# Attention of a fused transformer block: LayerNorm of x on GpSimd, K cubed by halves with a ScalarE square, a new order of ScalarE's copies, and fewer warming matmuls

**Profile.** One profiled execution on the slowest core, in us unless ns is written; L12 is line 12 of the kernel. 1 busy time (PEld: TensorE's weight loads), 2 busy tenths in 40 slices (PEclk: granted clock), 3 DMA queues, 4 the chain that ended last, 5 costly groups with the idle time before them and its releaser, 6 DMA issues.

```text
span 188.1 us, 3212 instructions; the slowest of 8 cores (186.6 to 188.1 us)
## 1 busy us (share of the span) xinstructions
PE 158.2 (84%) x1037; PEld 122.9 (65%) x1037; DVE 146.9 (78%) x581; ACT 68.7 (37%) x191; POOL 28.2 (15%) x59
## 2 busy tenths in 40 slices
PE   7999989999899998865039882559989999999993
PEld 2656769999799984433013451234579977899993
DVE  2596598667779897988999988999997896637663
ACT  4168334332566640427000046100135543453330
POOL 4244930710200002030000210001100001100000
PEclk9999999999999999999756998797999999999999
DMA  6799100000000000000000000000000000000000
GB/s 93 248 313 307 62 2 0 0 5 0 3 0 2 0 3 0 0 2 0 2 0 0 0 3 0 2 0 0 0 0 5 2 0 5 0 28 3 0 0 28
DMA packets 2817, 5.27 MB, mean 28 GB/s; under 512 B 368, under 2 KB 1648, under 8 KB 2672
## 3 DMA queue, kind: packets, MB, share of 16 engines
q1 hardware_dynamic: 2800, 5.06, 9.2%
HBM read 4.80 MB, written 0.26 MB: 27 GB/s over the span
## 4 chain that ended last, share of the span: by engine, by line
PE 41%; DVE 35%; POOL 7%; issue 7%; DMA 4%; ACT 2%; SPq 1%; POOLq 0%; DVEq 0%
PE down_bank L439 12%; DVE seg_v L1272 8%; DMA rows<-in_rows 4%; DVE warm_u L1262 4%; PE up_a L318 3%; PE up_b L318 3%; PE up_b L319 3%; POOL experts_lo L903 3%; PE up_b L320 3%; PE up_a L319 3%; PE up_a L320 3%; DVE rkv_u L1262 3%; DVE hidden L1191 2%; PE side L462 2%; DVE experts_f L1262 2%
## 5 line engine op out<-in xcount | busy, mean ns | idle before, releaser
L330 PE MATMUL down_bank<-warmer 128*128 128x512 bf16 x128 | 36.4, 431 | 11.0 <-DVE rkv_u L1262 9.7
L439 PE MATMUL down_bank<-down_w,hidden 128*128 128x128 f32 x240 | 32.1, 276 | 0.7 <-DVE hidden L1191 0.4
L330 PEld LDWEIGHTS down_bank<-warmer 128*128 128x128 bf16 x128 | 13.3, 108 | 27.4 <-DVE rkv_u L1262 10.1
L439 PEld LDWEIGHTS down_bank<-down_w,hidden 128*128 128x128 f32 x240 | 29.4, 191 | 1.3 <-issue 1.1
L720 ACT ACTIVATE silu<-up_a 128x256 f32<-128x256 f32 x32 | 12.3, 385 | 23.9 <-PE up_a L320 19.0
L1272 DVE SCALAR_TENSOR_TENSOR seg_v<-warm_u 128x64 f32<-128x64 f32 (+2 forms) x88 | 19.4, 225 | 1.4
L318 PE MATMUL up_a<-x_hi,experts_lo 128*128 128x256 f32 x56 | 18.9, 337 | 1.1 <-DVE hidden L1191 1.1
L318 PE MATMUL up_b<-x_hi,experts_lo 128*128 128x256 f32 x64 | 18.4, 288 | 0.0
L319 PE MATMUL up_b<-x_hi,experts_hi 128*128 128x256 f32 x64 | 18.0, 281 | 0.0
L320 PE MATMUL up_b<-x_lo,experts_hi 128*128 128x256 f32 x64 | 17.9, 280 | 0.0
L1191 DVE TENSOR_TENSOR hidden<-silu,up_a 128x256 f32<-128x256 f32 x32 | 13.3, 417 | 5.2 <-ACT silu L720 5.2
(11 more groups left out here) (242 smaller groups left out, 303.0 us busy)
## 6 DMA issues: line engine op xcount, KB each, us to landing
experts_f<-in_experts SPq DMA_DIRECT2D x4, 512.0 KB, 10.0
down_w<-in_down SPq DMA_DIRECT2D x1, 1024.0 KB, 11.8
x_tok<-in_x SPq DMA_DIRECT2D x1, 256.0 KB, 2.8
attn_w<-in_attn_w SPq DMA_DIRECT2D x1, 256.0 KB, 5.4
rkvo_w<-in_rkvo SPq DMA_DIRECT2D x1, 256.0 KB, 10.2
lif_w<-in_lif_w SPq DMA_DIRECT2D x1, 256.0 KB, 10.6
lif_f<-in_lif_w SPq DMA_DIRECT2D x1, 256.0 KB, 11.7
out_x<-moe_out SPq DMA_DIRECT2D x2, 128.0 KB, 2.0
```

What stands on the lines that cost most here:

```text
L330: mm(bank[:], warmer[:, 0:P], warmer[:], start=True, stop=True)
L439: last = mm(down_bank[:, at * C:(at + 1) * C], hidden[:, e % 2, c, j * P:(j + 1) * P], down_w[:, e, c], start=(c == 0), stop=(c == CHUNKS ...
```

**Old kernel.**

- median of 3 runs: 189.63 us (189.63 to 190.16)
- profiled execution, core 6, the slowest: span 188.1 us
- spans of the eight cores: 186.6 to 188.1 us
- busy: PE, DVE, ACT, POOL: 158.2, 146.9, 68.7, 28.2 us
- granted TensorE clock, 0 to 27 us: 1.00 of full speed
- first use of the loaded x (DVE), of the loaded constants (ACT): 3.59, 4.04 us
- GpSimd's first `rstd` done: 6.33 us
- first matmul of the first expert of A1 (PE): 25.21 us

**Computes.**

```python
def _L0_attn_a_ref(x, w_qkv, w_proj, b_proj, w_dwc, b_dwc):   # H = 16 heads of d = 8
    ...
    q = _norm_last(jax.nn.relu(q) + EPS)
    k = _norm_last(jax.nn.relu(k) + EPS)
    q = _norm_last(q ** FOCUS)                                # FOCUS = 3
    k = _norm_last(k ** FOCUS)
    kv = jnp.einsum('bhnd,bhne->bhde', k, v)
    z = 1.0 / (jnp.einsum('bhnd,bhd->bhn', q, k.sum(axis=2)) + EPS)
    out = jnp.einsum('bhnd,bhde,bhn->bhne', q, kv, z)
    ...
    conv = xp[:, 0:N, :] * w_dwc[:, 0] + xp[:, 1:N + 1, :] * w_dwc[:, 1] + xp[:, 2:N + 2, :] * w_dwc[:, 2] + b_dwc
    out = out + conv
    return jnp.einsum('bnc,oc->bno', out, w_proj) + b_proj
...
x = x + _L0_attn_a_ref(_layernorm(x), ...)
x = x + _L0_ffn_ref(_layernorm(x), ...)
x = x + _L0_attn_b_ref(_layernorm(x), ...)
x = x + _L0_ffn_ref(_layernorm(x), ...)
```

**Change tried.** LayerNorm's subtract and multiply for x go from VectorE to GpSimd. K is projected in two banks, one a half; each half goes through relu on VectorE, a square on ScalarE, and one VectorE operation for (relu + eps) times the square, in place of three operations over all tokens. ScalarE copies V before it takes the relu of Q, makes the taps ahead of all expert copies, and the last two expert copies after the transposed attention. GpSimd subtracts its second group of experts after the two `rstd` of the residual and not before. The warming matmuls go from 9, 13 and 10 to 6, 4 and 7.

```diff
@@ TensorE, attention
                 pe.wait_ge(s.warmer_set, 1)
-                keep_warm(9)
+                keep_warm(6)
                 pe.wait_ge(s.x_loaded, 16)
...
-                def by_token(bank, first, ready):
-                    for j in ALL:
-                        if first == C and j in (0, HT):
-                            pe.wait_ge(of_half[j // HT].mid_done, 1)
+                def by_token(bank, first, tiles):
+                    for j in tiles:
                         last = mm(bank[:, j * C:(j + 1) * C], x_mid[:, j * P:(j + 1) * P], qkv_w[:, first:first + C],
                                   start=True, stop=True)
-                    last.then_inc(ready, 1)
-
-                by_token(wide_banks[0], C, s.k_ps)
+                    return last
+
+                for h in (A, B):
+                    pe.wait_ge(of_half[h].mid_done, 1)
+                    by_token(k_banks[h], C, tiles_of(h)).then_inc(s.k_ps, 1)
                 pe.wait_ge(s.xn_done, 1)
                 transposes(side0, xn, ALL).then_inc(s.xnT_ps, 1)
-                by_token(side1, 2 * C, s.v_ps)
+                by_token(side1, 2 * C, ALL).then_inc(s.v_ps, 1)
                 pe.wait_ge(s.xnT_done, 1)
                 mm(wide_banks[1][:], qkv_w[:, 0:C], xnT[:], start=True, stop=True).then_inc(s.q_ps, 1)
-                keep_warm(13)
+                keep_warm(4)
...
-                keep_warm(10)
+                keep_warm(7)
@@ ScalarE, attention
+                act.wait_ge(s.zeros, 1)
+                for h in (A, B):
+                    act.wait_ge(s.k_relu_done, h + 1)
+                    activation(flat(part(k_square, h)), flat(part(k_relu, h)), ACT.Square, bias=eps[:, 0:1])\
+                        .then_inc(s.k_squared, 1)
                 act.wait_ge(s.xnT_ps, 1)
                 activation(xnT[:], side0[:, 0:N], ACT.Copy).then_inc(s.xnT_done, 1)
-                act.wait_ge(s.q_ps, 1)
-                st.did(activation(flat(q_relu), wide_banks[1][:], ACT.Relu))
-                st.settle()
-                act.wait_ge(s.zeros, 1)
-                activation(flat(q_square), flat(q_relu), ACT.Square, bias=eps[:, 0:1]).then_inc(s.q_squared, 1)
                 act.wait_ge(s.v_ps, 1)
                 act.wait_ge(ln_x.has_rstd[0], 1)
                 for j in ALL:
                     last = activation(v_tok[:, j, 0:C], side1[:, j * C:(j + 1) * C], ACT.Copy, scale=ln_x.rstd[:, j:j + 1])
                 last.then_inc(s.v_copied, 1)
-                for g in range(GROUPS - 2):
-                    split_experts(g)
+                act.wait_ge(s.q_ps, 1)
+                st.did(activation(flat(q_relu), wide_banks[1][:], ACT.Relu))
+                st.settle()
+                activation(flat(q_square), flat(q_relu), ACT.Square, bias=eps[:, 0:1]).then_inc(s.q_squared, 1)
                 activation(bias_w[:], ones[:], ACT.Copy, scale=cols[:, DWB:DWB + 1])
                 for tap, w in enumerate((cols[:, DW:DW + 1], centre_w[:, 0:1], cols[:, DW + 2:DW + 3])):
                     last = activation(tap_w[:, tap], proj_w, ACT.Copy, scale=w)
                 last.then_inc(s.taps_done, 1)
-                split_experts(GROUPS - 2)
-                act.wait_ge(s.gate_loaded, 16)
-                activation(gate_hi[:], gate_f[:], ACT.Copy).then_inc(s.gate_split, 1)
+                for g in range(GROUPS - 2):
+                    split_experts(g)
                 for h, bank in ((A, wide_banks[0]), (B, wide_banks[2])):
                     ...
-                split_experts(GROUPS - 1)
+                act.wait_ge(s.gate_loaded, 16)
+                activation(gate_hi[:], gate_f[:], ACT.Copy).then_inc(s.gate_split, 1)
+                for g in (GROUPS - 2, GROUPS - 1):
+                    split_experts(g)
@@ GpSimd
             rstd(ln_x, ALL)
+            pool.wait_ge(ln_x.has_rstd[0], 1)
+            for j in ALL:
+                last = g.tensor_scalar(xn[:, j], x_tok[:, j], ln_x.mv[:, j, 0:1], ln_x.rstd[:, j:j + 1],
+                                       ALU.subtract, ALU.mult)
+            last.then_inc(s.xn_done, 1)
             pool.wait_ge(s.rows_loaded, 16)
...
-            for n in (1, 2):
-                lo_experts(n)
+            lo_experts(1)
             pool.wait_ge(s.gate_split, 1)
             g.tensor_tensor(gate_lo[:], gate_f[:], gate_hi[:].bitcast(fp32), ALU.subtract).then_inc(s.gate_split, 1)
             for h in (A, B):
                 rstd(ln_res[0], tiles_of(h), h)
+            lo_experts(2)
@@ VectorE, attention
-                normalise(ln_x, lambda j: xn[:, j], lambda j: x_tok[:, j], ALL, s.xn_done)
-
-
-                dve.wait_ge(s.k_ps, 1)
-                for j in ALL:
-                    ins = v.tensor_scalar(k_relu[:, j], wide_banks[0][:, j * C:(j + 1) * C], ln_x.rstd[:, j:j + 1], 0.0,
-                                          ALU.mult, ALU.max)
+                dve.wait_ge(ln_x.has_rstd[0], 1)
+                for h in (A, B):
+                    dve.wait_ge(s.k_ps, h + 1)
+                    for j in tiles_of(h):
+                        ins = v.tensor_scalar(k_relu[:, j], k_banks[h][:, j * C:(j + 1) * C], ln_x.rstd[:, j:j + 1], 0.0,
+                                              ALU.mult, ALU.max)
+                    ins.then_inc(s.k_relu_done, 1)
+                for h in (A, B):
+                    dve.wait_ge(s.k_squared, h + 1)
+                    ins = v.scalar_tensor_tensor(flat(part(k_cube, h)), flat(part(k_relu, h)), ATT_EPS,
+                                                 flat(part(k_square, h)), ALU.add, ALU.mult)
                 st.did(ins)
-                st.settle()
-                st.did(v.tensor_scalar(flat(k_tok), flat(k_relu), ATT_EPS, None, ALU.add))
-                st.settle()
-                st.did(v.tensor_tensor(flat(k_cube), flat(k_tok), flat(k_tok), ALU.mult))
-                st.settle()
-                st.did(v.tensor_tensor(flat(k_cube), flat(k_cube), flat(k_tok), ALU.mult))
                 st.settle()
                 st.did(v.tensor_reduce(k_sum[:], by_head(k_cube), axis=AX, op=ALU.add))
```

More of the change, by code:

```diff
@@ L113, in build_program @@
         k_relu = sb("k_relu", [P, TILES, C])
-        q_relu, k_tok, v_tok = (sb(n, [P, TILES, C + (n == "v_tok")])
-                                for n in ("q_relu", "k_tok", "v_tok"))
+        q_relu, k_square, v_tok = (sb(n, [P, TILES, C + (n == "v_tok")])
+                                   for n in ("q_relu", "k_square", "v_tok"))
         q_square, q_cube, k_cube = (sb(n, [P, TILES, C]) for n in ("q_square", "q_cube", "k_cube"))
@@ L146, in build_program @@
         comb = sb("comb", [P, TILES, E])
-        z_tok, zT, x1n = xn, xnT, k_tok
+        z_tok, zT, x1n = xn, xnT, k_square
         f_u = experts_f[:, 0:FCH]
@@ L204, in build_program @@
         att_banks = [wide_banks[3], wide_banks[1]]
+        k_banks = [wide_banks[0], wide_banks[2]]
         down_bank = bank("down_bank")
@@ L212, in build_program @@
             warmer_set zeros twice_done xn_done xnT_ps xnT_done centre_done raw_ps mid_ps
-            k_ps q_ps v_ps v_copied k_done q_squared q_done kv_ps att_ps att_done attT_ps
+            k_ps q_ps v_ps v_copied k_relu_done k_squared k_done q_squared q_done kv_ps att_ps att_done attT_ps
             taps_done xb_done gate_split lif2_split
```

**Forecast.** The serial chain of small operations before A1's first expert (25.21 us) was taken as the bound. Gains of 2.3 + 0.3 = 2.6 us, less a little for contention, gave 2.4 us: 187.2 us, range 186.2 to 188.5.

**Outcome.** Slower: a run takes 0.94% more time than it did.

The kernel became slower: 191.59 us, the median of 4 runs (190.82 to 192.17), against 189.63 us for the kernel before, measured with it. The ratio is 1.0094, with a 95% interval of 1.006 to 1.0128. The slowest core decides the time, and the cores drifted apart. Over all runs the mean span of the eight cores rose from 187.5 to 188.6 us, the slowest core's (median) from 188.0 to 189.8 us.

The account below looks back on a forecast made before the run.

Parts of the forecast that it names:

- GpSimd's contention with VectorE: Deduction from the summed gain of 2.6 us for the two engines disturbing each other, called a little, leaving 2.4 us.
- ten free microseconds: The expert group moved behind the residual's rstd on GpSimd has until the fifth expert, about ten microseconds.
- K's part: Relu of K in halves from about 8.2 us, squares on ScalarE overlapping: head sums near 10.3 us, 2.4 us earlier.
- The opening warmers: Start of the kernel: six warmers end near 4.0 us, nine ran to 5.33; only 0.4 us counted, for slower later matmuls.
- GpSimd's share of x: Normalising x on GpSimd at the rate of its x_plus_b rows: about 2.3 us, from 6.33 to about 8.7.
- The Q branch: Ends last before the mask: Q's square at about 12.9 us, cube and mask near 14.1 instead of 16.38, 2.3 us gained.
- GpSimd free in time for the residual's root: With one expert group ahead of the residual's rstd, GpSimd no longer runs past its statistics: 0.2 to 0.4 us more.
- The way to the other side: Fewer warmers before the K-V product lower the clock; product, attention, taps take about twice as long: near 192 us; slower 0.06.

**Why the prediction was wrong.**

The prediction was 187.2 us, 2.4 us faster; the kernel took 191.59 us, 2 us slower, outside the range of 186.2 to 188.5. The main cause is that the change let GpSimd's two subtractions of expert weights (2.36 us each) start just ahead of VectorE operations that read SBUF alone, its own subtraction and half B's normalising, and these were held until GpSimd's ended. With the second of the two subtractions delayed until half B was normalised, and nothing else changed, the kernel took 190.38 us: 1.2 of the 2 us lost. The second cause is TensorE's clock, below.

**The step that failed.** The prediction put GpSimd's contention with VectorE at "a little", 0.2 us, and gave the moved group of experts ten free microseconds. It asked only when that group's result was needed, not what ran on VectorE meanwhile. On the slowest core VectorE's first subtraction took 3.02 us in place of 1.32, and half B's normalising 2.66 in place of 0.60. The trace of before already had the rule in it: GpSimd's first subtraction ended 0.2 us after VectorE's had started, and its second one, caught behind VectorE's, took 3.34 us in place of 2.36. Averaged over the cores of the profiled execution, the mask of the K-V product came 0.77 us earlier, the held subtraction took 0.85 back, GpSimd's earlier `rstd` gave 0.22, and half B's held normalising took 0.92. That leaves the start of the first mixture's half B 0.7 us later. Of the 0.92 us, 0.6 came back when the second subtraction was delayed; the rest stayed, because GpSimd's operation then held a difference of two elements in the router (0.43 us in place of 0.16). The metric lost more than this mean, 2 us, because the slowest core decides it and the cold opening below made three cores slower than the others.

The Trainium skill, "SBUF — State Buffer", section "SBUF: two separate sides", calls the port pair that VectorE and GpSimd share an exclusive lock and not a bandwidth split. Its section "Who interferes with whom" names a VectorE instruction with two SBUF inputs as one that contends with a GpSimd instruction that reads SBUF. The traces agree: two comparisons of 16 elements took 2.12 us in place of 0.26 beside a GpSimd subtraction, while a product with one operand in PSUM kept its 0.42 us.

Which operations were held is narrower than "all operands in SBUF". The subtraction, the comparisons and the difference in the router read two SBUF tensors. Half B's normalising reads one, 128x128 in float32, with two columns, and was held as well (2.40 us for a tile). `MAX8` (0.23 us) and the residual's statistics (0.49 us for two tiles, with or without GpSimd at work) also read SBUF alone, ran inside a GpSimd subtraction, and kept their durations. Over all traces 120 operations of the first kind started inside one of these subtractions and all 120 ended with it or later; of 112 `MAX8` and 80 operations of the statistics none did. The other GpSimd operation matters too: beside its power operation for `rstd`, a two-tensor operation of the recurrent block kept its 0.21 us.

**K's part was right where the clock was up.** The head sums were forecast for 10.3 us; on the five cores that were warm they began between 9.9 and 10.6. On the three others they began at 12.1 to 12.4, where the kernel before had 12.3 on average, so the whole gain was gone there.

**The opening warmers were mis-judged in sign.** The prediction counted 0.4 us of gain for six in place of nine. It had named the other side, longer matmuls at the slow opening rate, and priced it too low. Three of eight cores stayed slow until 9.1 to 10.7 us; their mask ended at 16.0 us on average against 14.8 on the five others, and they have the three longest spans (188.5 to 189.0 us against 187.6 to 188.1). With nine put back alone, all cores began the relu of K between 8.1 and 8.6 us, and the kernel took 190.84 us, 0.75 less than changed. (Those two intervals overlap a little, so the size is less sure than the mechanism: the matmuls of K took 0.61 us for four on all eight cores, against up to 1.06.)

**GpSimd's share of x was too small.** Forecast 2.3 us, measured 3.15: the rate was borrowed from a different operation, a sum of two tensors at 0.58 us a tile, where subtract and multiply by two columns take 0.79. It also began 0.3 us later than forecast, so x was ready at 9.8 us and not at 8.7. Behind x the chain was sized well: Q's square ended 4.3 us later, forecast 4.2. The mask therefore ended at 15.2 us on average, not at 14.1. The Q branch ended last, as forecast, on the five warm cores, 0.5 us behind the K-V product; on the three cold ones the product ended with it or up to 0.2 us later, at a mask of 15.8 to 16.1. The Trainium skill, "GPSIMD Engine Reference", section 4.1, has one-input operations as roughly at line rate on GpSimd; here a tile took 0.79 us against 0.28 on VectorE, and the measurement decides.

**What that wait then did.** It left TensorE idle ahead of the transposes, for 1.2 to 2.1 us on the changed kernel's five warm cores. With both long holds gone and nine opening warmers the kernel still took 190.47 us, because the two cores of eight with the longest wait, 2.06 us, went on at a granted clock of 0.5 for about three microseconds, and ended 1.0 to 1.7 us behind the six others. Five warming matmuls in the gap, alone, brought the cores' spans within 0.8 us and the time to 189.42; x back on VectorE, in place of them, to 189.11. Since the slowest core counts, a loss on two cores is a loss. The intervals with and without the five warmers overlap slightly (0.9953 to 1.001, 0.9998 to 1.0057), the clocks and spans by core do not.

**GpSimd free in time for the residual's root** was right: 0.22 us came from it.

**What was left of the gain.** With both long holds gone, nine opening warmers and the gap filled, the mask ended 1.1 us earlier than in the kernel before and not 2.3, half B of the first mixture started 0.6 us earlier, and the time was 0.3 us below 189.7, inside the noise. So the forecast of 2.4 us would have missed even without the main cause.

**The way to the other side** named 192 us, close to the result, but by a lower clock through product, attention and taps behind the nine of thirteen warmers cut ahead of the K-V product. No core of the profiled execution shows that: from 10.7 us, where the last core's opening ended, to 27 us the granted clock was 1.00 on all of them. The right number came from a wrong mechanism. A fall of the clock in the attention did occur, but in another gap: with both GpSimd subtractions delayed and the attention as in the changed kernel, two cores fell at 10.9 us, behind the wait for x, and only for about three microseconds.

**What stays open.** The changed kernel's slowest cores took up to 190.4 us in runs without a trace, against 189.0 in the profiled one. Whether these also dropped the clock after a gap was not seen. Spans above 189.1 us appear with half B's normalising held (6 of 32 in the changed kernel, 8 of 80 with nine opening warmers alone) and in none of 80 with only the second subtraction delayed, which points at a part of that hold that no trace shows. It may be why the profiled executions give 0.6 us for this hold and the metric 1.2. Nor is the price of the first held operation separated: taking it away as well moved the residual forward by 0.9 us behind the mask, but half of it went to a later `rstd`, and the metric stood still at 190.44 us.

**What to carry to other kernels.**

When work moves to or on GpSimd, lay its new time slot over VectorE's timeline and look for operations that read two tensors from SBUF, and for a subtract-and-multiply of one large float32 tensor there. In these traces each of them that started inside one of GpSimd's long subtractions ended only with it or later, however small it was, while work with an operand in PSUM, `MAX8` and the layer norm's statistics ran on. Place GpSimd's long operations beside those. Price a GpSimd operation by a row of the same operation, not of a similar one. Where eight cores run and the slowest counts, compare landmarks on all of them: a gap on TensorE that only some cores pay for in clock still sets the time, and a few matmuls in it are cheap.

**What the runs showed of the hardware.**

The granted clock went to its lower level of 1.2 GHz behind idle stretches of TensorE of 2.06 to 2.13 us, but not on every core that had one. Behind the wait for the held comparisons (2.06 to 2.09 us) six of eight cores fell in one kernel and five of eight in another. Nine cores over all the traces waited as long for GpSimd's x, and six of them fell; one of the three that did not is core 1 of the changed kernel.

The column of the granted clock shows 1.00 in the first ten microseconds of every core, yet the opening matmuls ran at half rate: six warmers stand 0.43 us apart there and 0.22 us later. The 1.00 is no reading there: the trace's records of the granted clock start at 10.7 us on core 4 of the changed kernel, and at 4.3 to 7.0 us in the kernel before, whose 1.00 for 0 to 27 us holds from there on. For the opening, durations have to be read instead of that column.

The hold works both ways and on tiny operations: `gate_lo`, 8 elements a partition on GpSimd, took 1.19 us behind VectorE's subtraction in place of 0.20, and `lead`, 2 elements on VectorE, 0.43 us behind GpSimd's in place of 0.16.
